# Reordered weight loads, scatters and expert accumulation, with an earlier table and twenty early expert blocks

### What is the reference?

```python
h = concat([tokens(x), txt], axis=1)                  # (16, 178, 192)
h = h + attention(layernorm(h))                       # 12 heads of 16
f = layernorm(h)
logits = f @ router_w.T + biases(f)
g, idx = top_k(logits, 2); gates = softmax(g)
for e in range(8):
    W1 = w_fast1[e] + m_gate1[e] * w_slow1[e] + h_fast1[e]   # 192 x 768
    W2 = w_fast2[e] + m_gate2[e] * w_slow2[e] + h_fast2[e]   # 768 x 192
    acc += gate[e] * (square(relu(f @ W1 + b1[e])) @ W2 + b2[e])
return h + acc
```

### Which lines change?

On the SyncE queue the loads of expert weights go ahead of the store of the output rows where their target is free from an earlier step. GpSimd issues all eight scatters of a pair together, and the accumulating transfers ahead of the second normalisation's root. The early table is made in step 16 instead of 17; in step 17 the first four tiles are loaded, the first is transposed and copied, and two up-weights are copied. `SOON` goes from 16 to 20, and the pieces of `rest` move by about one block. Functions that only moved are left out of the diff.

```diff
-        soon_scratch = table_scratch(free_v[1], free_v[2], ...)
+        soon_scratch = table_scratch(free_v[1], free_v[1], ...)
-        SOON_PAIR, SOON = 5, 16
+        SOON_PAIR, SOON = 5, 20
 # SyncE
+            def load_weights(s, ahead):
+                e = SLOW_UP_AT.get(s)
+                if on(e) and ahead == (UP_AT_OF[e - 1] < s):
+                    sp.wait_ge(up_prep, e)
+                    load_slow(e, slice(0, 2), slow_up_in)
+                e = SLOW_DOWN_AT.get(s)
+                if on(e) and ahead == (DOWN_AT_OF[e - 1] < s):
+                    sp.wait_ge(down_prep, e)
+                    load_slow(e, slice(2, 3), slow_down_in)
+                e = FAST_AT.get(s)
+                if on(e) and ahead:
...
+                    load_fast(e)
 # SyncE, step
+                load_weights(s, True)
+                if s == LAST:
+                    sp.wait_ge(tab_ok, 1)
+                    sp.wait_ge(sc_done, 128 * SOON_PAIR)
+                    for r in range(4):
+                        load_tile(r, r, False)
                 if on(r1):
                     store_out(r1)
-                e = SLOW_UP_AT.get(s)
...
-                    load_fast(e)
+                load_weights(s, False)
 # SyncE, blocks
-                if j == 2:
+                if j == 3:
                     store_out(B - 1)
 # TensorE
+                    if u == 10 and s == LAST:
+                        pe.wait_ge(tab_ok, 1)
+                        transpose_slots(0, 0, 0, False)
...
-                if j == 3:
+                if j == 4:
                     pe.wait_ge(xn2_ok, n(B - 1))
                     transpose_rows(pV, xn2[:, (B - 1) % 4]).then_inc(x2T_ps, 1)
-                if j == 4:
+                if j == 5:
                     router(B - 1)
-                if j == 7:
+                if j == 8:
                     pe.wait_ge(rank_ok, B // 2 - 1)
...
-            pe.wait_ge(tab_ok, 1)
+            transpose_slots(1, 1, 0, True)
+            up(0, 0, False)
             pe.wait_ge(o_cp, 2 * B)
-            transpose_slots(0, 0, 0, False)
-            up(0, 0, False)
-            transpose_slots(1, 1, 0, True)
 # ScalarE
+                if s == LAST:
+                    tile(0, 0, False)
...
-            tile(0, 0, False)
+            tile(1, 1, False)
             relu_tile(0, 0, False)
-            tile(1, 1, False)
+            normalize2(B - 2)
+            act.wait_ge(down_prep, E)
 # VectorE, step
-                    if s == LAST and u in (0, 3, 7):
...
-                        lists_soon((0, 3, 7).index(u))
+                    if s == LAST and u in (3, 4):
+                        if u == 3:
+                            dve.wait_ge(tab_ok, 1)
+                        stage_up(u - 3, u - 3)
...
+                    if s == LAST - 1 and u >= 9:
+                        if u == 9:
+                            dve.wait_ge(cnt_cp, 1)
+                            dve.wait_ge(pv_ok[(UNITS - 1) % UR], un(B - 3, UNITS - 1))
+                        lists_soon(u - 9)
...
-                    if on(e) and u == (4 if s > B else 11 if UP_AT.get(s) is not None else 8):
+                    if on(e) and u == (11 if s > B or UP_AT.get(s) is not None else 8):
                         combine_down(e)
...
-                if s == LAST:
-                    for i in range(8, 17):
-                        route(i, pair_of(s + 1))
 # VectorE, blocks
                 if j == 2:
+                    add_rows(B - 1)
+                    norm_aggregate(st2, mv2, ln2_st, ln2_mv, B - 1)
+                if j == 3:
                     probe_squares(B - 2)
                     rows_of_pair(B // 2 - 1, p_rank_late())
                     for i in range(3):
                         gate(i, B // 2 - 1)
-                    add_rows(B - 1)
-                    norm_aggregate(st2, mv2, ln2_st, ln2_mv, B - 1)
...
-                if 8 <= j < 12:
-                    lists(j - 8)
-            dve.wait_ge(tab_ok, 1)
-            stage_up(0, 0)
-            stage_up(1, 1)
+                if 9 <= j < 13:
+                    lists(j - 9)
             for r in range(2):
                 keep_gate_row(r, r, 0, False)
+            for i in range(8, 17):
+                route(i, B // 2 - 1)
             square(0, 0, False)
 # GpSimd, step
                 if on(kp):
-                    scatters(kp, 0, 5)
+                    scatters(kp, 0, 8)
                 if on(k):
                     count_before(k)
                 if on(r0):
                     probe_norms(r0)
-                if on(kp):
-                    scatters(kp, 5, 8)
+                hebb()
                 if on(k):
                     slot_tokens(k)
                 if on(r1):
                     rsqrt2(r1)
-                hebb()
                 if on(p2):
                     rsqrt1()
 # GpSimd, blocks: the pair-7 scatters of j 2..5 go to j 3..6, the pair-8 scatters of j 8..11 to j 10..13
```

More of the change, by code:

```diff
@@ L204, in table_scratch @@
                     d[0:1, 0:E * E].rearrange("p (a b) -> p a b", a=E))
-        soon_scratch = table_scratch(free_v[1], free_v[2], free_v[1][:, BLOCKS * E:], free_v[2][:, BLOCKS * E:])
+        soon_scratch = table_scratch(free_v[1], free_v[1], free_v[1][:, BLOCKS * E:], free_v[1][:, BLOCKS * E + E * LIST_TILES:])
         late_scratch = table_scratch(free_p[:, 2 * C:], free_p[:, 2 * C + BLOCKS * E:], free_p[:, 2 * C + 2 * BLOCKS * E:],
@@ L317, in build_program @@
         UP_AT = {0: 0, 2: 1, 4: 2, 6: 3, 9: 4, 12: 5, 14: 6, 16: 7}
+        UP_AT_OF = {e: s for s, e in UP_AT.items()}
         DOWN_AT = {0: 0, 2: 1, 4: 2, 7: 3, 10: 4, 13: 5, 15: 6, 17: 7}
+        DOWN_AT_OF = {e: s for s, e in DOWN_AT.items()}
         def pair_of(s):
@@ L464, in spread_heads, with load_tile @@
                                 tile[64 + 32 * a:96 + 32 * a].rearrange("x c t -> x (c t)").bitcast(F32)).then_inc(done, 16)
+            def load_tile(j, r, guard):
+                table = tabi_soon if isinstance(j, int) and j < SOON else tabi
+                row = sp.value_load(table[0:1, j:j + 1] if isinstance(j, int) else table[0:1, bass.ds(j, 1)],
+                                    min_val=0, max_val=SPARE - 128)
+                if guard:
+                    sp.wait_ge(idx_ok, j - 3)
+                    sp.wait_ge(sx_ps, j - 3)
+                sp.dma_start(xs[r][:], slots_dram[bass.ds(row, 128), :]).then_inc(xs_in[r], 16)
+            def load_weights(s, ahead):
[9 more added lines that the diff above has]
+                if on(e) and ahead:
+                    if e == 1:
+                        sp.wait_ge(a_pre, PRE_STAGE)
+                        sp.wait_ge(t_pre, PRE_T)
+                        sp.wait_ge(v_pre, PRE_V)
+                        sp.wait_ge(g_pre, PRE_G)
+                    else:
+                        sp.wait_ge(hebb_down_in[(e - 2) % 2], 16 * turns(e - 2, 2))
+                        sp.wait_ge(hebb_up_in[(e - 2) % 2], 32 * turns(e - 2, 2))
+                    load_fast(e)
             def step(s):
@@ L640, in counts, with transpose_slots @@
                 mm(dst, kon[0:HT, K_ONE:K_ONE + 128], cum[:, 4, :], start=True, stop=True).then_inc(cnt_ps, 1)
+            def transpose_slots(j, r, t, guard):
+                pe.wait_ge(xs_in[r], 16 * t + 16)
+                if guard:
+                    pe.wait_ge(sx_ok, 3 * j)
+                tr(pX[:, 0:128], xs[r][:, 0:CA], ident)
+                tr(pX[0:CT, 128:256], xs[r][:, CA:C], ident).then_inc(sx_ps, 1)
             def step(s):
@@ L781, in _ @@
             U = [pS, pT]
[L783 to L788, removed]
             def up(j, par, guard):
@@ L955, in slot_channels, with tile @@
                 sc.copy(slot_rows[0:HT, :, c, 0:C], xn2[:, i:i + 2].rearrange("p b a c -> p (b a) c")).then_inc(slot_cp, 1)
+            def tile(j, par, guard):
+                act.wait_ge(sx_ps, j + 1)
+                if guard:
+                    act.wait_ge(u_ps, j - 1)
+                sc.copy(sxa[par], pX[:, 0:128]).then_inc(sx_ok, 1)
+                for x_ in range(2):
+                    sc.copy(sxt[par][CT * x_:CT * x_ + CT, :], pX[0:CT, 128:256]).then_inc(sx_ok, 1)
             def step(s):
@@ L1025, in _ @@
             run_steps(step)
[L1027 to L1033, removed]
             def relu_tile(j, par, guard):
@@ L1056, in rest @@
                 if j == 0:
-                    normalize2(B - 2)
                     copy_channels(B - 2)
@@ L1065, in rest @@
                     normalize2(B - 1)
+                if j == 4:
                     copy_channels(B - 1)
-                if j == 4:
+                if j == 5:
                     copy_routes(B - 1)
-                if j == 6:
+                if j == 8:
+                    second_weight(B // 2)
                     slot_channels(0, B // 2)
-                if j == 7:
-                    second_weight(B // 2)
+                if j == 9:
                     slot_channels(1, B // 2)
-            tile(0, 0, False)
```

(58 more changed lines are left out.)

### What does the profiler show before the change?

How to read it: one execution, slowest core, us unless ns; L and a number is a source line. 1 busy time by engine, 2 the same in 40 slices (tenths; PEclk the granted TensorE clock), 3 DMA queues, 4 the chain that set the end, 5 groups by cost and what they waited for, 6 DMA issues and landing times.

```text
span 721.2 us, 15078 instructions
## 1 busy us (share of the span) xinstructions
PE 604.4 (84%) x4444; PEld 503.3 (70%) x4445; DVE 412.9 (57%) x1195; ACT 303.6 (42%) x959; POOL 281.9 (39%) x390
## 2 busy tenths in 40 slices
PE   0750679997988999999897986988879999999991
PEld 0750576775766767766675755888869999999991
DVE  0342525565687676788765554647745555555551
ACT  1300214353564553565453333544425555544450
POOL 6021011243137273655535263265733333333332
PEclk9985565596899795899778588999999999999997
DMA  9582466766457475575726332133242222232221
GB/s 265 187 180 75 128 172 119 196 119 140 128 115 158 97 200 99 127 198 128 158 81 153 72 71 62 12 70 54 55 93 41 41 42 43 44 44 44 44 23 17
DMA packets 75666, 73.84 MB, mean 102 GB/s; under 512 B 16858, under 2 KB 64562, under 8 KB 75554
## 3 DMA queue, kind: packets, MB, share of 16 engines
q1 hardware_dynamic: 48696, 52.66, 27.4%
q0 software_dynamic: 25536, 19.66, 18.9%
q10 hardware_dynamic: 1376, 0.82, 0.6%
HBM read 45.42 MB, written 16.55 MB: 86 GB/s over the span
## 4 chain that ended last, share of the span: by engine, by line
PE 44%; DMA 22%; SPq 15%; issue 6%; DVE 6%; ACT 3%; POOL 2%; DVEq 1%; ACTq 0%; POOLq 0%
PE pQ L814 8%; DMA out_rows<-probs,gate_row 6%; PE pQ L688 5%; DMA hA<-h_tokens 4%; SPq L462 4%; PE pS L803 4%; PE pS L656 4%; PE pS L798 4%; PE pT L798 3%; DMA kdiag<-qk_lo 3%; SPq L411 3%; SPq L431 3%; PE pT L670 3%; PE pT L593 2%; PE pV L626 2%
## 5 line engine op out<-in xcount | busy, mean ns | idle before, releaser
L968 ACT ACTIVATE probs<-pT 89x356 f32<-89x356 f32 x192 | 88.7, 464 | 169.6 <-PE pT L670 166.4
L1739 POOL DMA_INDIRECT out_rows<-probs,gate_row x52 | 89.1, 1713 | 153.0 <-DVE probs L1508 68.8
L1399 DVE TENSOR_REDUCE mx<-pS 89x2 f32<-89x356 f32 x192 | 96.3, 521 | 54.6 <-PE pS L656 52.7
L814 PE MATMUL pQ<-experts,vboth 128*128 x624 | 112.4, 330 | 0.9 <-DVE vboth L1503 0.9
L814 PEld LDWEIGHTS pQ<-experts,vboth 128*128 128x128 f32 x624 | 101.8, 192 | 2.1 <-issue 1.5
L656 PE MATMUL pS<-kdiag,qpack 96*89 96x356 f32 x192 | 82.5, 434 | 23.9 <-DMA kdiag<-qk_lo 16.3
L1489 DVE TENSOR_TENSOR vboth<-stage_s 128x384 f32<-128x384 f32 x104 | 57.7, 558 | 64.5 <-ACT stage_s L1041 64.5
L670 PE MATMUL pT<-qpack,kdiag 98*89 98x178 f32 x384 | 75.9, 294 | 1.6 <-DMA qpack<-mT 1.1
L1623 POOL DMA_INDIRECT slots<-slot_rows,rowi x64 | 68.0, 1063 | 21.3 <-issue 20.4
L670 PEld LDWEIGHTS pT<-qpack,kdiag 98*89 98x89 f32 x384 | 67.4, 194 | 8.8 <-issue 3.4
L798 PE MATMUL pS<-vboth,up_w 128*128 128x128 f32 x312 | 63.9, 288 | 5.9 <-issue 2.8
(11 more groups left out here) (272 smaller groups left out, 1237.1 us busy)
## 6 DMA issues: line engine op xcount, KB each, us to landing
xs<-slots SPq DMA_DIRECT2D x52, 97.0 KB, 2.0
experts<-in_L_ffn_w_fast SPq DMA_DIRECT2D x8, 576.0 KB
stage_s<-in_L_ffn_w_slow SPq DMA_DIRECT2D x8, 576.0 KB, 5.8
experts<-in_L_ffn_h_fast POOLq DMA_DIRECT2D x8, 576.0 KB, 8.2
qpack<-qk_hi SPq DMA_DIRECT2D x32, 133.5 KB
kdiag<-qk_hi SPq DMA_DIRECT2D x64, 66.8 KB
experts<-in_L_ffn_w_fast SPq DMA_DIRECT2D x8, 384.0 KB
stage_s<-in_L_ffn_w_slow SPq DMA_DIRECT2D x8, 384.0 KB
```

The lines of the kernel that those rows point to most:

```text
L814: last = mm(pQ[:, 0:C], hid[par][:, k * 128:(k + 1) * 128], experts[:, bass.ds(ew, 1), c0:c0 + C].rearrange("p a w -> p (a w)"), start=(k ...
L968: sc.activation(probs[:, u % UR].rearrange("p h t -> p (h t)"), pT[u % 2][0:HT, 0:2 * T], ACT.Exp).then_inc(ex_ok[u % UR], 1)
L1399: v.tensor_reduce(mx[:, :, pp, a], pS[u % 2][0:HT, 0:2 * T].rearrange("p (h t) -> p h t", h=2), AX.X, ALU.max).then_inc(mx_ok[u % UR], 1)
L1739: g.indirect_dma_start(out, bass.IndirectOffsetOnAxis(ap=gate_row[r][:, 1:2].bitcast(U32), axis=0), ygate[r % 2], None, compute_op=ALU.add ...
```

### How long did it take before?

| what | before |
|---|---|
| median of 3 runs | 731.2 us (727.86 to 733.12) |
| the profiled execution: its time, its span | 723.4 us, 721.2 us |
| TensorE matmul busy | 604.4 us (84%) |
| VectorE, ScalarE, GpSimd busy | 412.9, 303.6, 281.9 us |
| mean granted TensorE clock | 0.854 |
| TensorE busy, 400 to 450 us | 40.98 of 50 us |
| TensorE busy, 520 to 550 us | 24.93 of 30 us |
| TensorE busy, 600 to 650 us | 50.00 of 50 us |

### What happened to the run time?

Run time went down by 3.9%.

The changed kernel took 706.9 us (median of 4 runs, 697.5 to 713.0) against 729.8 us before (727.9 to 733.1): a ratio of 0.961, with a 95% interval of 0.949 to 0.972, so 22.8 us less between the medians. The forecast was 717 us. The interval is wide because single runs of one kernel differ by 2% and more; the ratio leaves out runs more than 1.5% above a kernel's fastest, the medians hold all.

The account below looks back on a forecast made before the run. From about 440 us TensorE was taken to set the pace; 9 (way in) + 5 (turn) + 2 (attention steps) - 2 (crowding) = 14 us saved, all where TensorE stood still, giving 717 us, range 707 to 727.

Parts of the forecast that it names:

- the way into the expert blocks: Last attention step to the first expert products: TensorE's waits on the combine and two slot tiles shrink, together about 9 us.
- the turn from the early to the late table: In the expert blocks: TensorE's 5.1 us wait for a slot tile should vanish with twenty early blocks, 5 us.
- the attention steps: Steps before the expert blocks: 2 us credited for weights starting sooner, 2 us taken back for crowding.
- crowded steps: Earlier attention steps: list work and two weight copies crowd them, 2 us taken back.
- weights start a little sooner: Transfers in the attention steps: weights start a little sooner, credited with 2 us.
- The way to slower that was named: GpSimd: accumulations ahead of the second normalisation's root delay it, 22 us, giving 739 us; held unlikely, slower by over 1% 0.08.
- moving the combine of the last expert's weights to the step's end: Last attention step: with the table one step back, ends VectorE work and waits before the attention output is normalised, 4 us.
- slot tiles loaded early: First slot tile loaded and transposed inside the last step: removes most of 3.4 us before the first expert product.
- copying the second tile ahead of the first ReLU: Start of the expert blocks: takes away the 1.96 us wait at 445.70.

### Why the prediction fell short

The forecast was 717 us, 14 us less, with a range from 707 us; the kernel took 706.9 us. The direction was right, and so were two of the three places named, the way into the expert blocks and the turn from the early to the late table. The third, the attention steps, was priced at nothing. The size was too small, and the measured median lies just under the range.

**The main cause** of the measured 22.8 us is the sum of two things of which the forecast priced only one: TensorE's stalls around the expert blocks (about 16 us) and the new order of GpSimd's and SyncE's work in the attention steps (about 8 us on top). With the order in the steps put back and all else changed, the kernel took 714.8 us against 730.8 us before, 16 us less; the forecast had 14 us for this. With the order alone changed it took 716.1 us, 14.6 us less; the forecast had 2 us for it and took 2 us off for crowded steps, so nothing. The two do not add up to 22.8 us. One overlap is seen in the traces: both take away TensorE's wait of 2.8 us ahead of the last step's output projection, which stood behind VectorE's wait for the last expert's weights.

How large the order's part is stays open. The four runs with the order put back (702.9 to 719.2 us) and the four of the changed kernel (697.5 to 713.0 us) overlap, and their traces do not show where the 8 us lie. A part also goes with the clock: the line through time and mean granted clock of 26 runs of the kernel before falls 5.3 us for each 0.01, and against it the runs with the order alone changed lie 3.9 to 7.7 us lower, those of the changed kernel 15.5 to 19.2 us, those with the order put back 13.0 to 19.7 us. At an equal clock that makes the order some 6 us alone and 2 us on top, as estimates from these runs. Whether the new order raised the clock is not separated.

**The step that failed** is "weights start a little sooner, and I credit 2 us", set off by 2 us for crowded steps. Read as the weight loads on SyncE it was of the right order: alone they gave 3.9 us. It missed what the same edit does on GpSimd, where the accumulating transfers now go out ahead of the normalisation's root: with that order alone changed the kernel took 720.8 us against 729.4 us, 8.6 us less. Which half is larger is not shown, as the intervals overlap and at an equal clock the two come to 2.1 us for GpSimd and 3.4 us for SyncE. In the trace with GpSimd's order alone the last step fell from 17.7 to 13.3 us: 2.8 us because the last expert's accumulation is issued 4 us sooner against the step's other work and TensorE's wait of that length is gone, the rest with the clock (0.90 and 1.00). TensorE's waits for the spread keys fell too, from 12.0 to 8.3 us, but its waits for row maxima rose from 7.1 to 10.0 us, so the steps before ended only 1.0 us sooner. No run isolates the 2 us taken off for crowded steps. That the keys come sooner because the accumulations are out of their way on the shared DMA engines is argued and not isolated: no run moved the accumulations without also moving the scatters. The Trainium skill, page "DMA: Bandwidth & Descriptors", section "Queues, rings and completion order", has each DMA engine take turns between the queues that have work for it; the trace is in keeping with that in so far as a change on GpSimd's queue alone shortened waits for transfers of SyncE's queue (12.0 to 8.3 us), but no run here shows the turns themselves.

**The way to slower that was named** was that the accumulations, issued ahead of the second normalisation's root, hold it up by 22 us. It had its mechanism but not its price. Ahead of the second root the accumulations do hold it up: ScalarE's waits for that root from 100 to 435 us, absent from the list before, read after:

```profile
ACT xn L934 <- POOL rs L1614: 8.7, 5, 2.7
```

That is 8.7 us on ScalarE, far from 22 us, and whatever of it reaches the path is outweighed: with only GpSimd's order changed the kernel took 720.8 us against 729.4 us.

**The way into the expert blocks** was forecast at 9 us, of which 4 us by moving the combine of the last expert's weights to the step's end, 3.4 us by slot tiles loaded early, 2 us by copying the second tile ahead of the first ReLU. Traced: the last step got 2.4 us longer instead of 4 us shorter, tile 0 came 3.5 us sooner after the addition, tile 1 followed 5.0 us sooner: 6.1 us together. The tiles were priced well, the copy too low, and the combine's 4 us did not show. In the last step TensorE bound itself. Windows of that step, first before (stretch, length, busy us and instructions of TensorE, its weight loads, VectorE, ScalarE and GpSimd, granted clock, DMA share, GB/s):

```profile
415.10:432.80 17.70, 14.23 (x113) 10.15 (x111) 10.72 (x32) 7.04 (x19) 11.99 (x16) 0.90 0.39 75
```

and after:

```profile
412.90:433.00 20.10, 18.75 (x113) 13.20 (x111) 11.01 (x33) 7.20 (x19) 12.57 (x19) 0.66 0.47 94
```

The same matmuls took 18.75 us at a granted clock of 0.66 (mostly the lower of the two levels, 1.2 GHz) and 14.23 us at 0.90. At 0.66 TensorE was busy for 18.75 of the step's 20.10 us, and the wait taken from VectorE is hidden. With twenty early blocks alone, where the combine was not moved, the step was also slow: 19.4 us at 0.65. So the clock of this step varies between executions of the same code. But in all three traces with the combine moved the step took 19.3 to 20.1 us at 0.66 to 0.73, and in the five without it 13.3 to 19.4 us at 0.65 to 1.00. What the moved combine is worth, and whether moving it draws the lower clock, stays open.

**The turn** from the early to the late table was forecast at 5 us, the length of one wait for a slot tile. It gave 6.7 us in the traces and 8.8 us in the runs with that number alone changed, 721.9 us. The wait was sized rightly; the blocks after it came slower too. TensorE stood 5.07 us, until 534.85 us, and the two stretches after it read before:

```profile
534.85:537.00 2.15, 2.15 (x8) 2.12 (x9) 0.00 (x0) 1.38 (x6) 0.00 (x0) 0.50 0.62 121
537.00:538.60 1.60, 1.60 (x8) 1.60 (x7) 1.16 (x4) 0.96 (x4) 0.00 (x0) 0.66 0.29 63
```

The granted clock was 0.50 right behind the stand and 0.66 next, against 1.00 over the same two tiles after, where TensorE did not stand. The Trainium skill, page "TensorE: Matmul & The Clock Gate", Part 1, says that the throttled clock is the default and activity releases it; the trace agrees, with 0.50 behind the stand and 1.00 from 538.60 us on, when TensorE had worked without a gap.

**Left out of the forecast** were the pieces of the last two batches, one block later. They cleared blocks 1 to 9 (47.8 us with the pieces put back, 41.9 us as changed), but from block 9 on a new wait appears: TensorE's longest wait there is 3.6 us, at 484.1 us, when VectorE is held by the routing of the last pair, which waits 2.93 us for GpSimd. With the pieces put back the kernel took 703.6 us, so they do not carry the result.

That the 14 us forecast for the stalls came close to the 16 us measured is in part luck. In the traced pair the combine's 4 us are missing and the last step got 2.4 us longer; 3 us more from the second tile's copy, 1.7 us more from the turn and 2.2 us from blocks 1 to 15, which the forecast left out, made up for that.

### What carries over to other kernels?

When an edit reorders queues, price every transfer and instruction that moves, on each queue, and not the ones that its description names first: here the loads that the forecast credited gave 3.9 us by the medians, and GpSimd's order, which it credited with nothing, 8.6 us. A wait that shrinks in a list can come back under another name, as 2.9 of 3.7 us did here, so add up all waits of the instruction and look at when the step ends. A wait of the engine that sets the pace can cost its length and the slower clock after it, here 6.7 us for 5.07 us, so read the granted clock behind the gap too. Where executions of one kernel differ by 2%, compare a traced pair stretch by stretch, let runs price the stretches that vary, and compare runs at like clocks as well as by medians.

### What did the hardware show that was not expected?

Executions of the same code differed here where TensorE's clock did. Up to tile 0 the kernel before and the one with twenty early blocks run the same code, yet tile 0 was copied at 438.7 us in one trace and at 447.0 us in the other; their mean granted clocks were 0.854 and 0.842. The four runs of the changed kernel line up the same way: spans of 695.6, 703.7, 706.6 and 711.1 us at granted clocks of 0.871, 0.854, 0.849 and 0.847. The expert blocks do not vary so: from tile 17 to the end all eight traces took 179.1 to 180.2 us.
